# Three lots of 3, 3 and 4 tiles in the last stage, and no turned identities at the end of attention

**Trace summary.** One profiled execution on the slowest core, in us unless ns is written; L12 is line 12 of the kernel. 1 busy time (PEld: TensorE's weight loads), 2 busy tenths in 40 slices (PEclk: granted clock), 3 DMA queues, 4 the chain that ended last, 5 costly groups with the idle time before them and its releaser, 6 DMA issues. The chain is left out here.

```text
span 1039.7 us, 17826 instructions
## 1 busy us (share of the span) xinstructions
PE 987.0 (95%) x6733; PEld 752.3 (72%) x6733; DVE 863.3 (83%) x1224; ACT 483.9 (47%) x785; POOL 245.4 (24%) x341
## 2 busy tenths in 40 slices
PE   5999999989999999988998998999978999999897
PEld 4567666656666666688998998544448999999773
DVE  4989889615699996789899991799999999999835
ACT  1112222325466567855675773311115766666360
POOL 3020202014236873632111110011002222111023
PEclk9999999989999999999999998999988999999979
DMA  8302201025253110569999983576519999996003
GB/s 274 100 21 82 61 21 41 26 82 204 97 170 104 46 45 8 140 143 234 264 217 215 253 184 82 165 168 147 149 38 243 213 198 194 209 254 143 1 1 99
DMA packets 44496, 138.70 MB, mean 133 GB/s; under 512 B 7153, under 2 KB 12705, under 8 KB 41626
## 3 DMA queue, kind: packets, MB, share of 16 engines
q0 software_dynamic: 15952, 63.60, 30.1%
q1 hardware_dynamic: 25684, 68.73, 21.3%
q10 hardware_dynamic: 2794, 5.50, 1.5%
HBM read 66.81 MB, written 19.81 MB: 83 GB/s over the span
## 5 line engine op out<-in xcount | busy, mean ns | idle before, releaser
L1518 PE MATMUL p_sums<-h,work 125*125 (+1 forms) x1300 | 148.3, 276 | 4.5 <-ACT work L1465 4.5
L1518 PE MATMUL p_sums<-h,counts_then_work 125*125 (+1 forms) x1300 | 147.7, 275 | 4.4 <-ACT counts_then_work L1465 4.4
L1518 PEld LDWEIGHTS p_sums<-h,work 125*125 125x125 f32 x1300 | 147.1, 190 | 4.8 <-issue 4.8
L1518 PEld LDWEIGHTS p_sums<-h,counts_then_work 125*125 125x125 f32 x1300 | 146.4, 189 | 4.6 <-issue 4.6
L984 ACT ACTIVATE relu_scores<-p_scores 125x500 f32<-125x500 f32 x200 | 102.9, 593 | 79.7 <-PE p_scores L1133 79.6
L1465 ACT ACTIVATE counts_then_work<-counts_then_work,a_src_times_slope 125x1250 f32<-125x1250 f32 x80 | 106.6, 1337 | 68.9 <-DMA counts_then_work<-weights_then_logs 38.5
L1465 ACT ACTIVATE work<-work,a_src_times_slope 125x1250 f32<-125x1250 f32 x79 | 102.9, 1336 | 54.2 <-DVE work L1355 29.3
L1350 DVE SCALAR_TENSOR_TENSOR counts_then_work<-weights_then_shift_rows,a_src_times_rest 128x1250 f32<-128x1250 f32 x80 | 118.4, 1512 | 1.6 <-PE p_sums L1518 1.4
L1350 DVE SCALAR_TENSOR_TENSOR work<-weights_then_shift_rows,a_src_times_rest 128x1250 f32<-128x1250 f32 x76 | 112.6, 1515 | 6.7 <-PEq L813 3.1
L1147 PE MATMUL p_heads<-relu_scores,v 125*64 125x250 f32 x800 | 95.3, 380 | 0.0
L1043 DVE CUSTOM_DVE_ANT_0 weights_then_logs<-weights_then_logs 125x1250 bf16<-125x1250 f32 x40 | 62.3, 1557 | 25.4 <-ACT weights_then_logs L966 22.4
(11 more groups left out here) (328 smaller groups left out, 1492.2 us busy)
## 6 DMA issues: line engine op xcount, KB each, us to landing
counts_then_work<-weights_then_logs POOLq DMA_DIRECT2D x48, 625.0 KB, 8.6
weights_then_shift_rows<-shift_rows SPq DMA_DIRECT2D x16, 1250.0 KB, 7.5
work<-weights_then_logs POOLq DMA_DIRECT2D x31, 625.0 KB, 8.3
weights_then_logs<-a_src_rows SPq DMA_DIRECT2D x8, 625.0 KB, 14.5
h_rows<-weights_then_logs SPq DMA_DIRECT2D x10, 451.5 KB
counts_then_work<-a_src_rows SPq DMA_DIRECT2D x7, 625.0 KB, 3.8
h<-h_rows SPq DMA_DIRECT2D x3, 1128.8 KB
weights_x<-in_L_mix_w_qkv ACTq DMA_DIRECT2D x3, 1024.0 KB, 16.2
```

The lines of the kernel that those rows point to most:

```text
L1518: last = pe.matmul(p_o[i][d // PB][0:R, d % PB * OW:(d % PB + 1) * OW], p[j][0:R, d * R:(d + 1) * R], values, start=j == 0 and d % PB == 0 ...
```

**Starting point.**

| | before |
|---|---|
| median of 3 executions | 1035.17 us (1030.39 to 1039.35) |
| profiled execution, its own time | 1041.44 us |
| span of its profile | 1039.7 us |
| TensorE busy | 987.0 us, 95% |
| VectorE busy | 863.3 us, 83% |
| mean granted TensorE clock | 0.973 |
| granted clock, 974 to 984.5 us | 1.00 |
| granted clock, 984.5 to 986 us | 0.52 |
| granted clock, 993.5 to 1004 us | 0.50 |
| granted clock, 1006 to 1035 us | 1.00 |
| granted clock, 445 to 448 us | 1.00 |
| granted clock, 448 to 452 us | 0.58 |

**Reference program.**

```python
x = x + gnn(xn, edges, ...) + mix(xn)        # mix: relu(q k^T) v, layer norm, w_out; gnn ends with log_softmax
# ffn of the normalised x:
logits = x @ router_w.T
probs, idx = top_k(softmax(logits), 2)
pos = place of each (token, expert) pair among its expert's pairs
keep = pos < 512
y = gelu(x @ w1.T + b1) @ w2.T + b2
out = sum over the kept pairs of prob * y    # added to x
```

**Patch.** The last stage has three groups of tiles, 0 to 2, 3 to 5 and 6 to 9, and VectorE makes each of the two later ones by itself, statistics and normalised rows. TensorE does `turn`, `router` and `hidden` group by group; a sixth bank, that of the logits, takes the last result of `hidden`. The 30 turned identities between the groups are gone, and so are the 20 at the end of attention.

```diff
             for n in (UNITS - 2, UNITS - 1):
                 values(n)
-            keep_clock(pe, p_s[0], ident, 20)
...
-    GROUPS = ((0, 3), (3, 7), (7, T))
+    GROUPS = ((0, 3), (3, 6), (6, T))
...
         def h_bank(g, k):
             t0, t1 = GROUPS[g]
-            w = (t1 - t0) * R
-            return p_h[(2 * g + k) % len(p_h)][:, 0:w]
+            return (p_h + [p_l])[KF * g + k][:, 0:(t1 - t0) * R]
...
             def hidden(g, m):
                 t0, t1 = GROUPS[g]
-                if 2 * g + m == len(p_h):
-                    pe.wait_ge(h_out, 1)
+                if KF * g + m == len(p_h):
+                    pe.wait_ge(logits_out, NG)
...
-                pe.wait_ge(h_out, 1 if t == 0 else 2 if t < RING - 1 else NG)
+                pe.wait_ge(h_out, 1 if t == 0 else 2 if t < GROUPS[1][1] else NG)
...
-            for t in range(*GROUPS[0]):
-                turn(t)
-            router(0)
-            for m in range(KF):
-                hidden(0, m)
-            keep_clock(pe, p_h[2 + KF - 1], ident, 30)
-            for g in range(1, NG):
+            for g in range(NG):
                 for t in range(*GROUPS[g]):
                     turn(t)
                 router(g)
-            for m in range(KF):
-                hidden(1, m)
+                for m in range(KF):
+                    hidden(g, m)
             positions()
-            for m in range(KF):
-                hidden(2, m)
             for t in range(T):
                 product(t)
...
-            def second_lot():
-                own, part = slice(f.early, D), slice(0, f.early)
+            def last_totals():
                 link(dve.tensor_scalar(last_total[:, :], last_raw[:, :, s.C2], 1e-16, None, ALU.add))
                 link(dve.reciprocal(last_inv[:, :], last_total[:, :]))
                 dve.sem_inc(last_inv_ready, 1)
-                for t in range(LOT, T):
+
+            def later_lot(t0, t1):
+                own, part = slice(f.early, D), slice(0, f.early)
+                for t in range(t0, t1):
                     last = dve.tensor_tensor(mix[:, t, part], mix[:, t, part], x1[:, t, part], ALU.add)
                 link(last)
-                for t in range(LOT, T):
+                for t in range(t0, t1):
                     last = dve.bn_stats(f.stat[:, t, 0, :], mix[:, t, part])
                 link(last)
...
-            second_lot()
+            last_totals()
+            for lot in GROUPS[1:]:
+                later_lot(*lot)
```

More of the change, by code:

```diff
@@ L1981, in residual_and_ffn @@
     KF = F // 128
-    GROUPS = ((0, 3), (3, 7), (7, T))
+    GROUPS = ((0, 3), (3, 6), (6, T))
     NG = len(GROUPS)
+    STARTS = [t0 for t0, _ in GROUPS]
+    assert 2 * NG == 6
     LOT = GROUPS[0][1]
@@ L2130, in exp @@
             def exp(t):
-                if t in (0, LOT):
-                    act.wait_ge(neg_ready, 2 if t else 1)
+                if t in STARTS:
+                    act.wait_ge(neg_ready, STARTS.index(t) + 1)
                 if t:
@@ L2189, in second_lot @@
                 dve.sem_inc(last_inv_ready, 1)
-                for t in range(LOT, T):
+            def later_lot(t0, t1):
+                own, part = slice(f.early, D), slice(0, f.early)
+                for t in range(t0, t1):
                     last = dve.tensor_tensor(mix[:, t, part], mix[:, t, part], x1[:, t, part], ALU.add)
                 link(last)
-                for t in range(LOT, T):
+                for t in range(t0, t1):
                     last = dve.bn_stats(f.stat[:, t, 0, :], mix[:, t, part])
                 link(last)
[L2196 to L2200, removed]
+                dve.wait_ge(last_out, t1 - LOT)
+                new = x1[:, t0:t1, own]
+                link(dve.tensor_tensor(new, new, f.gnn_bias[:, None, own].to_broadcast([R, t1 - t0, D - f.early]), ALU.add))
+                f.row_statistics(dve, link, t0, t1)
+                for t in range(t0, t1):
                     if t >= RING:
```

**Predicted.** The last stage's chain of waits, VectorE's statistics through TensorE to the store, was taken as the bound. An earlier first product (near 1005.5 to 1006, not 1017.18) gave 11 to 11.5 us, taken as 10: 1025 us, range 1018 to 1031.

**Effect.** Change in run time: -0.64%.

| | before | after |
|---|---|---|
| median of 9 executions each | 1035.86 us (1030.39 to 1039.54) | 1027.77 us (1025.05 to 1034.34) |
| ratio to before, 95% interval | | 0.9936 [0.9908, 0.9963] |
| profiled execution, its own time | 1041.44 us | 1030.65 us |
| span of its profile | 1039.7 us | 1028.6 us |
| TensorE busy | 987.0 us | 973.7 us |

What follows compares the result with a forecast made beforehand.

Steps and rivals of the forecast that it cites:

- VectorE's first row near 978, the next lot near 990, TensorE without a gap: Last stage: VectorE's lot of three gives its first row near 978, its lot of four takes 979.5 to 990.
- The half microsecond expected in front of tile 6: Last stage: TensorE's hidden of tiles 3 to 5 and VectorE's lot of four both end about 990, gap near 0.5 us.
- The first product near 1005.5 to 1006: Last stage: after turns 3 us, router 3.8, hidden 6.7, positions 1.6, the first product starts there instead of at 1017.18.
- VectorE's split and TensorE's order, summed as one step: Last stage: VectorE's smaller lots and TensorE's group-by-group work counted in one sum, 11 to 11.5 us off the profile.
- 11 us in this profile, nearer 5 us with the full clock in both: Last stage: 11 to 11.5 us off the profiled execution, nearer 5 us if both kernels keep full clock.
- 10 us for a typical execution: Whole kernel: gain taken as 10 us, giving 1025 us.
- The chance of over 1%: Whole kernel: faster by over 1% put at 0.50, within 1% at 0.46, slower at 0.04.
- The 30 identities between the groups: Last stage, before tile 3's turn: TensorE idled 2.07 us behind these identities; the gap goes with the change.
- Taking out the 20 identities at the end of attention costs at most half a microsecond: End of attention: identities of 2.41 us go, TensorE already idled 3.02 us behind them; longer idle costs at most 0.5 us.
- The other side, half clock in the last two groups without identities, 1038 us: Last two groups and behind attention: short gaps lower the clock, no gain left, 1038 us; slower had chance 0.04.

**Why the prediction was right in direction and a little too large in size.**

Main cause: TensorE was without useful work for 5.35 us of the last stage (979.25 to 984.60 in the first trace of before), between `hidden` of the first group and the first turn of tile 3, because VectorE made seven tiles' statistics in one pass; behind that gap it worked partly at half clock. With lots of three and four and `hidden` placed between them, that gap is 0, and the stage from its first turn to its first product with `w2` takes 37.7 and 39.4 us in two traces instead of 46.0 to 48.6 in three. The changed kernel with VectorE back in one pass shows it: TensorE waited 5.35 us again, the stage took 47.3 us, and the time was that of before (ratio 1.0002 [0.997, 1.0035]).

The other two traces of the old last stage (one of before once more, one of before without the 20 identities at the end of attention) are different inside. Their first group ran at half clock and ended late; the stretch without useful work was then 3.3 us, of which VectorE's rows explain 0.4 and the 30 identities the rest. Set the first of them (45.98 us) beside the trace of the new last stage that also had its first group at half clock (39.35 us): of the 6.6 us between them 3.3 are this stretch and 3.3 longer routers and `hidden` groups (1.6 in the first group, 1.7 behind it), which is the clock. So about half of the gain is the stretch and half the clock here too.

The kernel's time fell from 1035.86 to 1027.77 us, ratio 0.9936 [0.9908, 0.9963].

- *VectorE's first row near 978, the next lot near 990, TensorE without a gap.* Right: 977.73 and 989.36. The half microsecond expected in front of tile 6 did not come, since `hidden` of the second group lasted until 990.99.
- *The first product near 1005.5 to 1006.* The trace has 1006.00. One term inside this sum missed: `hidden` of tiles 3 to 5 took 6.65 us and not 5.26, as the clock fell at 984 after all. It lasted into the half microsecond that was counted for a wait behind it, and the stage began 0.37 us earlier than in the trace that the sum started from. That the first product still came at 1006.00 is in part luck.
- *VectorE's split and TensorE's order, summed as one step.* Right to take them together, since neither half alone gave a gain that can be measured. With VectorE back in one pass the ratio to before was 1.0002; with the lots kept but the hidden groups behind the routers the wait moved in front of tile 6, 4.06 us, and the ratio was 1.0011 [0.9976, 1.0047].
- *11 us in this profile, nearer 5 us with the full clock in both.* Right as mechanism: with 48 identities instead of 30, which kept the clock up and left the order as it was, the stage took 43.3 us, 5.6 us more than with the change.
- *10 us for a typical execution.* This is the step that was too large. Measured were 8.1 us between medians and 6.6 us by the ratio. No working led from the 5 and the 11 to the 10: the profiled execution was 6 us above the median, and yet nearly its whole gain was taken as typical. The sum rested on one trace of the kernel before, and that one had the longest of the three last stages seen with that code: 48.55, 47.59 and 45.98 us. Against the two traces of the new last stage (37.74 us, and 39.35 us with the attention identities kept) the mean difference is 8.8 us (47.4 less 38.5). The chance of over 1% was put at one half on the strength of that sum; 0.64% was measured.
- *The 30 identities between the groups.* The prediction gave them no cost, as TensorE was idle behind them, and that holds for one of three traces. When the clock falls in the first group of tiles, that group's `hidden` ends later, the identities are behind it and tile 3 waits 2.7 us for them (981.6 to 984.3 in the trace of before once more). Their removal is thus part of the gain in some executions. It is no gain by itself with VectorE in one pass, as that kernel had none of them and the ratio 1.0002; no run took them alone out of the kernel before, so their share is not measured.
- *Taking out the 20 identities at the end of attention costs at most half a microsecond.* The prediction gave no working for it. The traces show no cost: the first graph layer starts 3.4 us behind VectorE's last copy with and without them. The clock behind it stayed at half for longer in three of four traces without them, but the layer's 101st product came 13.4 to 14.0 us behind its first, against 13.4 to 15.0 us with them. The times lean the other way: removing them alone gave 1.0031 [0.9994, 1.0068], and the change with them kept had 0.9887 [0.9831, 0.9943] against 0.9936 for the whole change. Each of the two is within its noise, both point to a loss of 0.3 to 0.5%, and no trace shows where it would arise: from the layer's first product to the last stage's first turn the traces have 516.3 to 520.3 us with them and 515.4 to 520.0 us without, too wide a spread to settle it. That stays open.
- *The other side, half clock in the last two groups without identities, 1038 us.* It came in part only. In the trace of the change the clock fell to 0.59 in the second group (984.5 to 988), which cost some 1.7 us; behind 988 it was 1.00 up to the products in both traces of the new stage, with gaps of under a microsecond. It did come where the gap stayed open: 12.5 us at 0.50 behind the 5.35 us wait.

What stays open: why single traces and medians differ by some 3 us for a few kernels, such as the one with the hidden groups behind the routers. The first turn of the last stage came anywhere from 962.97 to 968.63 us in eight traces, and 3 us apart in two executions of the same program, so a few microseconds of the whole time are decided ahead of the last stage.

**What to carry to other kernels.**

When one engine makes inputs in a batch for another, cut the batch so that a chunk of the consumer's independent work covers each next chunk, and move that work there; either half alone gave nothing here that could be measured. Filling a wait with dummy matmuls bought back clock in one trace here but not the wait, and the dummies stood on the critical path as soon as what preceded them was late. Before a sum counts time at half clock as gain, profile the old kernel more than once.

**What the runs showed of the hardware.**

- The same program had its half clock in different places: in the last stage of before from 984.5 to 988 and from about 992 to 1005 in one execution, from 968 to 978 and for some 3 us of 995 to 999 in another. The Trainium skill, page "TensorE: Matmul & The Clock Gate", Part 1, says that one kernel had 6, 11 or 14 matmuls at the lower clock at its start, from run to run. The two traces here agree for stretches in the middle of a kernel: their places and lengths varied too.
- Once down, the clock could stay down for long though TensorE was busy by the profile: 9.67 of 10 us busy at a mean of 0.51 (before, in that second execution), 11.59 of 12.5 us at 0.50 (the changed kernel with VectorE in one pass). In front of the first of these lay gaps of only 0.86, 0.34 and 0.68 us; the same three gaps stood in front of the first group in the changed kernel, and there the clock was 1.00 from 968 to 981.5 us.
- Where no wait follows, a half clock costs all that it takes: in the changed kernel with the attention identities kept, the first router and hidden took 3.3 us longer than at full clock (5.22 + 6.01 against 2.83 + 5.09), and the next turn came 3.3 us later (13.92 us behind the first one, against 10.62).
- A longer idle went with a longer half clock behind it in three of four traces: with 5.35 us of idle at the barrier behind attention the mean clock of 8 us around the next layer's start was 0.79, 0.58, 0.62 and 0.57, and with 3.01 us of idle 0.79, 0.79, 0.79 and 1.00.
